# Gate and up projections of two gated layers in seven block products instead of eight

### Which function is being tuned?

```python
# M, with h2 = rmsnorm(h)
mlp = silu(h2 @ gate_w.T) * (h2 @ up_w.T) @ down_w.T
# F
up = xf @ W_up.T
gate = silu(xf @ W_gate.T)
y = (gate * up) @ W_down.T
```

### Which lines change?

For all tiles of M and F but the first two of each layer (21 tiles), the 2x2 blocks (gate and up features by two halves of the depth) times (even and odd token tiles) are computed as seven block products in place of eight. GpSimd forms three weight sums for each tile (`sums`) and splits them and the weights; VectorE forms four sums of the tokens (`x_sums`, `x_third`, `x_fourth`) and their low parts once in each layer, while the first two tiles run in the old form. The products of a tile accumulate on top of each other in PSUM, with ScalarE copying banks between them and VectorE adding. M now has blocks of 4, 3, 3 and 4 tiles, F of 3, 4 and 4. The first token tiles of a down phase are split in two parts (all but the last feature tile, then that), over three staging buffers. The loops are written out in place of hardware loops. The core of the diff:

```diff
 def plan():
-    blocks = [Block("M", 0, 6, False), Block("M", 6, 4, False), Block("M", 10, 4, True),
-              Block("F", 0, 6, False), Block("F", 6, 5, True),
+    blocks = [Block("M", 0, 4, False), Block("M", 4, 3, False), Block("M", 7, 3, False), Block("M", 10, 4, True),
+              Block("F", 0, 3, False), Block("F", 3, 4, False), Block("F", 7, 4, True),
               Block("A", 0, 0, True, attention=True),
               Block("E", 0, 4, False), Block("E", 4, 4, True)]
...
+        if b.seven:
+            early += 3
+            for tile in range(b.first + b.straight, b.first + b.tiles):
+                u = Unit(len(units), b, tile, tile == b.first + b.tiles - 1)
+                u.bank = (b.first + b.tiles - 1 - tile) % 2
+                u.former = sets[u.bank]
+                sets[u.bank] = u
+                units.append(u)
+                b.units.append(u)
...
+BANKS = ((0, 1, 2), (4, 5, 3))
...
+            def lo_sums(layer, tile):
+                s = tile % 2
+                pool.wait_ge(S[f"ux_hi{s}"], seven_use(layer, tile) + 1)
+                pool.tensor_tensor(ux_lo[s][:, :, :, :].rearrange("p a k n -> p a (k n)"), rx[s][:, :, :],
+                                   ux_hi[s][:, :, :, :].rearrange("p a k n -> p a (k n)").bitcast(F32), ALU.subtract
+                                   ).then_inc(S[f"ux_lo{s}"], 1)
...
+            def sums(layer, tile):
+                s = tile % 2
+                w = raw[s][:, :].rearrange("p (a n) -> p a n", a=4)
+                wait(pool, f"raw_in{s}", 16 * (use(layer, tile) + 1))
+                wait(pool, f"ux_lo{s}", seven_use(layer, tile))
+                step(pool.tensor_tensor(rx[s][:, 0, :], w[:, 2, :], w[:, 3, :], ALU.add))
+                step(pool.tensor_tensor(rx[s][:, 1, :], rx[s][:, 0, :], w[:, 0, :], ALU.subtract))
+                pool.tensor_tensor(w[:, 2, :], w[:, 0, :], w[:, 2, :], ALU.subtract).then_inc(S[f"sums{s}"], 1)
+                pool.tensor_tensor(rx[s][:, 2, :], w[:, 1, :], rx[s][:, 1, :], ALU.subtract
+                                   ).then_inc(S[f"sums{s}"], 1)
...
+                for u in b.units:
+                    first = u.at == b.straight
+                    freed, own = heir(b.layer, u.tile - 1), heir(b.layer, u.tile)
+                    if not first:
+                        lo_up(*freed)
+                    if u.last:
+                        for v in range(3):
+                            stage_lo(b, v, v, "early")
+                    if not first and sevens(*freed):
+                        lo_sums(*freed)
+                    if not first and not u.last:
+                        prepare(*own)
+                if b.layer == "E":
...
+                if b.seven:
+                    for u in range(3):
+                        stage_lo(b, u, u, "late")
+                    last = b.units[-1]
+                    for tile in range(3, NT):
+                        stage_lo(b, tile, tile % 3)
+                        if b.layer == "F" and b.final and tile in (4, 6):
+                            mix_rest(tile // 2 - 2)
...
+                        if len(b.units) > 1:
+                            prepare(*heir(b.layer, last.tile))
+                        rest_of(*heir(b.layer, last.tile))
+                        prepare(*heir(b.layer, last.tile + 1))
...
+            def sum_hi(b, i):
+                wait(act, f"xs_sum{i}", 1 + (b.layer == "F"))
+                if i == 4:
+                    copy(halves(xT_hi, 0, 1), halves(part4, 0, 1), "xs_hi_done4")
+                else:
+                    copy(xs_hi[i - 1][:, :, :], part[i - 1][:, :, :], f"xs_hi_done{i}")
...
+                if b.seven:
+                    sum_hi(b, 1)
...
+                if b.seven:
+                    sum_hi(b, 2)
+                    sum_hi(b, 3)
+                activate(b, last + 1, 1)
...
+            def unit(b, u):
+                first = u.at == b.straight
+                b0, b1, b2 = BANKS[u.bank]
+                freed = heir(b.layer, u.tile - 1)
+                act.wait_ge(S["m1_mm"], u.index + 1)
+                if b.straight:
+                    wait(act, "h_done", b.group1)
+                copy(gate_even[u.bank][:, :], bank[b0][:, :], "top_done")
+                if not first:
+                    wait(act, "m4_mm", u.index)
+                    hi_up(*freed)
+                act.wait_ge(S["m5_mm"], u.index + 1)
+                if u.former is not None:
+                    act.wait_ge(S["odd_done"], u.former.index + 1)
+                copy(up_odd[u.bank][:, :], bank[b2][:, :], "fifth_done")
+                if first and b.straight:
+                    sum_hi(b, 4)
+                if not first:
+                    hi_sums(*freed)
+                if u.last:
+                    if b.straight:
+                        wait(act, "h_done", b.group1)
+                    for v in range(3):
+                        stage_h(b, v, v, "early")
+                act.wait_ge(S["m6_mm"], u.index + 1)
+                copy(gate_odd[u.bank][:, :], bank[b0][:, :], "second_done")
+                act.wait_ge(S["c11_done"], u.index + 1)
+                act.activation(gate_even[u.bank][:, :], gate_even[u.bank][:, :], ACT.Silu).then_inc(S["g11_done"], 1)
+                if u.at % 2 == 0:
+                    hi_down(b, u.at // 2)
+                act.wait_ge(S["c12_done"], u.index + 1)
+                act.activation(gate_odd[u.bank][:, :], gate_odd[u.bank][:, :], ACT.Silu).then_inc(S["g12_done"], 1)
+                if u.last:
+                    for v in range(3):
+                        stage_h(b, v, v, "late")
             act.preload_act_table(ACT.Silu)
...
+            def x_sums(b):
+                one, two, other = quarters(part[0][:, :, :]), quarters(part[1][:, :, :]), quarters(rest[0][:, :, :])
+                dve.wait_ge(S["xT_lo_done"], b.norm0)
+                dve.tensor_tensor(one, f32(halves(xT_hi, 0, 1)), f32(halves(xT_hi, 0, 0)), ALU.subtract)
+                link(dve.tensor_tensor(other, f32(halves(xT_lo, 0, 1)), f32(halves(xT_lo, 0, 0)), ALU.subtract))
+                dve.tensor_tensor(one, one, other, ALU.add).then_inc(S["xs_sum1"], 1)
+                wait(dve, "xs_sum1", 1 + (b.layer == "F"))
+                link(dve.tensor_tensor(two, f32(halves(xT_hi, 1, 1)), one, ALU.subtract))
+                dve.tensor_tensor(two, two, f32(halves(xT_lo, 1, 1)), ALU.add).then_inc(S["xs_sum2"], 1)
+            def x_third(b):
+                three, other = quarters(part[2][:, :, :]), quarters(rest[2][:, :, :])
+                dve.tensor_tensor(three, f32(halves(xT_hi, 1, 1)), f32(halves(xT_hi, 0, 1)), ALU.subtract)
+                link(dve.tensor_tensor(other, f32(halves(xT_lo, 1, 1)), f32(halves(xT_lo, 0, 1)), ALU.subtract))
+                dve.tensor_tensor(three, three, other, ALU.add).then_inc(S["xs_sum3"], 1)
+            def lo_first(layer, tile):
+                s = tile % 2
+                dve.wait_ge(S[f"w_hi{s}"], use(layer, tile) + 1)
+                dve.tensor_tensor(up_lo[s][:, :, :, :], raw[s][:, :].rearrange("p (a k n) -> p a k n", a=2, k=KD),
+                                  up_hi[s][:, :, :, :].bitcast(F32), ALU.subtract).then_inc(S[f"w_lo{s}"], 1)
+                dve.wait_ge(S[f"ux_hi{s}"], seven_use(layer, tile) + 1)
+                dve.tensor_tensor(ux_lo[s][:, :, :, :].rearrange("p a k n -> p a (k n)"), rx[s][:, :, :],
+                                  ux_hi[s][:, :, :, :].rearrange("p a k n -> p a (k n)").bitcast(F32), ALU.subtract
+                                  ).then_inc(S[f"ux_lo{s}"], 1)
+            def x_fourth(b):
+                wait(dve, "up_mm", b.group1)
+                wait(dve, "xs_sum3", 1 + (b.layer == "F"))
+                four, other = halves(part4, 0, 1), halves(rest4, 0, 1)
+                wait(dve, "xs_lo_done2", 1 + (b.layer == "F"))
+                dve.tensor_tensor(four, f32(halves(xT_hi, 1, 0)), quarters(f32(xs_hi[1][:, :, :])), ALU.subtract)
+                link(dve.tensor_tensor(other, f32(halves(xT_lo, 1, 0)), quarters(f32(xs_lo[1][:, :, :])), ALU.subtract))
+                dve.tensor_tensor(four, four, other, ALU.add).then_inc(S["xs_sum4"], 1)
+            def x_rest(b, i):
+                wait(dve, f"xs_hi_done{i}", 1 + (b.layer == "F"))
+                if i == 4:
+                    dve.tensor_tensor(halves(xT_lo, 0, 1), halves(part4, 0, 1), f32(halves(xT_hi, 0, 1)), ALU.subtract
+                                      ).then_inc(S["xs_lo_done4"], 1)
+                else:
+                    dve.tensor_tensor(xs_lo[i - 1][:, :, :], part[i - 1][:, :, :], f32(xs_hi[i - 1][:, :, :]),
+                                      ALU.subtract).then_inc(S[f"xs_lo_done{i}"], 1)
...
+                if b.seven:
+                    x_sums(b)
+                    x_third(b)
+                else:
+                    lo_down(b, p)
+                product(b, g + 2, 0, 2 * p, 1)
+                if b.seven:
+                    x_rest(b, 1)
```

(176 more changed lines are left out.)

503 lines of the change are left out of this document (299 added, 204 removed).

### What does the profiler show before the change?

The page is one execution under the profiler, slowest core; times in us unless marked ns, Lnnn a source line. Parts: engine busy times, 40 slices in busy tenths (PEclk is TensorE's granted clock), DMA queues, the critical chain, the costliest instruction groups (busy, mean ns, idle before and its releaser), DMA issues.

```text
span 776.6 us, 9700 instructions
## 1 busy us (share of the span) xinstructions
PE 732.6 (94%) x3232; PEld 576.8 (74%) x3232; DVE 334.7 (43%) x734; ACT 276.9 (36%) x485; POOL 225.5 (29%) x156
## 2 busy tenths in 40 slices
PE   3899999998999999999999999999999999999991
PEld 1577645776788888888887888888878886787771
DVE  5655533798511111121228511112115883543477
ACT  2324406663222311231235422321224765324333
POOL 2200033663022540251243022540225211422341
PEclk9999999999999999999999999999999999999996
DMA  7698102000021200120210012200020001101002
GB/s 272 258 240 193 55 0 81 1 2 1 28 71 64 82 0 28 56 79 1 81 55 26 28 58 78 81 1 27 27 68 27 1 0 55 54 2 27 1 27 81
DMA packets 15665, 45.03 MB, mean 58 GB/s; under 512 B 2064, under 2 KB 2064, under 8 KB 14608
## 3 DMA queue, kind: packets, MB, share of 16 engines
q1 hardware_dynamic: 14768, 38.32, 14.7%
q0 software_dynamic: 864, 6.29, 3.9%
HBM read 42.51 MB, written 2.10 MB: 57 GB/s over the span
## 4 chain that ended last, share of the span: by engine, by line
PE 77%; DVE 11%; DMA 4%; issue 3%; ACT 3%; POOL 1%; SPq 0%; ACTq 0%; DVEq 0%; POOLq 0%
PE bank L1275 23%; PE bank L1277 23%; PE bank L1276 23%; PE bank L1372 4%; DMA raw<-in_w_in 3%; PE bank L1284 2%; DVE xT_lo L920 1%; DVE stat L882 1%; DMA lat_fc<-in_fc 1%; DVE acc L972 1%; PE bank L1312 1%; DVE y L1066 1%; PE bank L1320 1%; POOL rb L464 1%; POOL st_lo L456 1%
## 5 line engine op out<-in xcount | busy, mean ns | idle before, releaser
L1275 PE MATMUL bank<-xT_hi,up_hi 128*128 128x512 f32 x544 | 214.6, 394 | 6.4 <-DVE xT_lo L920 5.5
L1277 PE MATMUL bank<-xT_hi,up_lo 128*128 128x512 f32 x544 | 213.0, 392 | 0.0
L1276 PE MATMUL bank<-xT_lo,up_hi 128*128 128x512 f32 x544 | 212.8, 391 | 0.0
L366 POOL TENSOR_TENSOR up_lo<-raw,up_hi 128x1024 fp32r<-128x1024 f32 (+1 forms) x35 | 74.8, 2140 | 264.0 <-ACT up_hi L505 263.8
L1116 DVE TENSOR_TENSOR hT<-sg,bank 128x512 f32 (+1 forms) x66 | 45.3, 688 | 228.8 <-PE bank L1277 207.4
L456 POOL TENSOR_TENSOR st_lo<-hT,st_hi 128x512 fp32r<-128x512 f32 (+2 forms) x56 | 83.8, 1502 | 153.2 <-ACT st_hi L698 153.1
L1275 PEld LDWEIGHTS bank<-xT_hi,up_hi 128*128 128x128 f32 x544 | 102.9, 189 | 30.3 <-DVE xT_lo L920 4.9
L1277 PEld LDWEIGHTS bank<-xT_hi,up_lo 128*128 128x128 f32 x544 | 102.8, 189 | 21.8
L1276 PEld LDWEIGHTS bank<-xT_lo,up_hi 128*128 128x128 f32 x544 | 102.9, 189 | 21.2 <-issue 0.2
L679 ACT ACTIVATE sg<-bank 128x512 f32<-128x512 f32 x66 | 39.4, 597 | 192.5 <-PE bank L1277 192.5
L1275 PE MATMUL bank<-wd_hi,st_hi 128*128 128x512 f32 x264 | 103.5, 392 | 0.5 <-POOL st_lo L456 0.4
(11 more groups left out here) (166 smaller groups left out, 837.8 us busy)
## 6 DMA issues: line engine op xcount, KB each, us to landing
raw<-in_up_M SPq DMA_DIRECT2D x14, 512.0 KB, 3.3
wps<-in_wp POOLq DMA_DIRECT2D x6, 1024.0 KB, 11.4
raw<-in_up_F SPq DMA_DIRECT2D x11, 512.0 KB, 3.3
raw<-in_down_M SPq DMA_DIRECT2D x7, 512.0 KB, 3.4
raw<-in_w_in SPq DMA_DIRECT2D x5, 512.0 KB, 7.0
raw<-in_down_F SPq DMA_DIRECT2D x5, 512.0 KB, 3.3
xres<-in_x SPq DMA_DIRECT2D x4, 512.0 KB, 7.6
wps<-in_wp SPq DMA_DIRECT2D x1, 2048.0 KB, 9.9
```

Of the source, the lines that this page charges most:

```text
L366: pool.tensor_tensor(dst, src, hi.bitcast(F32), ALU.subtract).then_inc(S[f"w_lo{slot}"], 1)
L1275: pe.matmul(out, s_hi, m_hi, start=first, stop=False)
L1276: pe.matmul(out, s_hi, m_lo, start=False, stop=False)
L1277: return pe.matmul(out, s_lo, m_hi, start=False, stop=last)
```

### What were the times without the change?

| | |
|---|---|
| median of 3 runs | 778.91 us (776.64 to 780.16) |
| the profiled execution, its own time | 778.54 us |
| its span in the trace | 776.6 us |
| TensorE matmuls busy | 732.6 us, 94% of the span, 3232 instructions |
| VectorE busy | 334.7 us, 43% |
| ScalarE busy | 276.9 us, 36% |
| GpSimd busy | 225.5 us, 29% |
| mean granted TensorE clock | 0.986 of full speed |
| TensorE's share of the chain that ended last | 77% |

### What was expected?

The prediction took TensorE to bound the gated layers: 778.9 us, less 28.6 for removed matmuls, plus 13 for layer openings and 4 for down phases and block ends, gave 767 us, 8 in 10 between 754 and 783.

### What happened to the run time?

The kernel now needs 3.1% more time.

The changed kernel took 802.35 us (median of four runs, 801.28 to 803.81) beside 778.75 us for the kernel before on the same chip: a ratio of 1.0307, with a 95% interval of 1.0277 to 1.0337. It is 23.6 us slower, where 767 us was forecast.

The account below looks back on a forecast made before the run.

Parts of the forecast that it names:

- the openings: Start of layers M and F: TensorE waits for VectorE's token sums and splits, 6.5 us each, 13 us added.
- the saving: Over 21 tiles, 48 matmuls become 42 in each: 126 fewer at 0.227 us, about 28.6 us removed.
- the steady tiles: Tiles of 9.5 us in M and F: the other engines' loads fit, so TensorE's pace is kept.
- strongest way to slower: GpSimd's weight sums and splits miss every tile by 1.5 us; with openings 32 us more, 799 us; chance of slower 0.15.
- about 16 us: Each layer's opening: VectorE's time from the last `xT_lo` to the fourth product, with some eight 1024-wide operations of 1.22 us.
- the block ends: Two more down phases and seven block ends, last tile passing VectorE, ScalarE and GpSimd: perhaps 0.6 us each, 4 us.

### Why the kernel became slower and the prediction was wrong

**The main cause.** The seven products saved what they should, and work that the change put on VectorE and GpSimd at the edges of the layers and blocks took more back. Summed over TensorE's matmuls, the excess over its own pace of 0.227 us grew by 50.4 us in four kinds of place: 10.3 us and 10.5 us in the openings of M and F (where the token sums are formed and the first tile in seven products starts), 15.8 us in the down phases of the three blocks of three tiles, and 13.8 us at the end of F. With the token sums formed from the high parts alone (a shorter computation than the full one), GpSimd's work at the end of F reordered and the unneeded wait for the down split taken away, all at once, the kernel took 772.27 us, 0.9943 of the kernel before, where the change as it stands took 1.0307.

**Right: the saving and the steady tiles.** The prediction took 126 matmuls at 0.227 us, 28.6 us, and expected the other engines to keep up within a tile. TensorE has exactly 126 instructions fewer, and in the steady tiles its starts stay 0.22 to 0.23 us apart with no wait. So the strongest way to slower that it named, GpSimd missing each tile's weights by 1.5 us and a time of 799 us, did not occur; that the time of 802.35 us lies near this number is chance.

**Wrong in size: the openings, 13 us forecast, 20.8 us measured.** The prediction put VectorE's work from the last `xT_lo` to its fourth product into `hT`, for which TensorE waits, at "about 16 us", and that step failed. VectorE took 22.2 us for it in M (205.2 to 227.4) and 18.9 us in F (447.3 to 466.2). The operations were priced at 1.22 us each as if VectorE were alone. While GpSimd worked beside it, most of the 1024-wide token sums took 1.65 us in M; in F, with GpSimd idle, the same sums took 1.22 us. Later, beside GpSimd's splits, a 768-wide split took 3.13 us and a 1024-wide one 2.82 us in both layers; with GpSimd's splits narrowed in F they took 0.97 and 1.25 us. The load of each engine had been added up for itself, and the two taken as independent.

The Trainium skill, "SBUF — State Buffer", section "Who interferes with whom", says that VectorE and GpSimd hold one pair of SBUF ports by an exclusive lock, and that a VectorE instruction with two SBUF inputs contends with a GpSimd instruction that reads SBUF. The traces agree: VectorE's slow operations end when GpSimd's running one ends or about one operation of their own after it, GpSimd's 256-wide sums took 1.6 to 1.8 us beside VectorE's token sums and 0.74 us alone, and VectorE's additions and products with a PSUM bank as one input kept their 0.68 us. At the end of F an operation with a single SBUF input was held as well, so two inputs are not the only case here: a 128x2 `TENSOR_SCALAR` took 2.32 us beside a GpSimd split.

The length of the work matters as well as the lock. Dropping seven of eleven sum operations in each opening brought back 9.9 us; cutting GpSimd's two splits in F's opening to a few columns brought no clear gain (798.52 us, ratio 1.0276), since the wait moved to the next item of VectorE's and ScalarE's queues.

**Wrong: the block ends, 4 us forecast, 15.8 us measured in three of the seven.** The prediction followed the last tile of `hT` through VectorE, ScalarE and GpSimd and found 0.6 us at each end. It overlooked that TensorE also waits, ahead of the early parts of the down phase (those that leave out the last tile), for the down weights of the whole block, and that in a block of three tiles the third tile's down split stands in VectorE's queue behind the last unit's products. TensorE waited 2.1, 2.1 and 2.7 us there. With the early parts no longer waiting for it, the two down phases in M lost 2.5 us where they had lost 10.2 us, and 7.5 us of the kernel's loss came back.

**Missed: the end of F, 13.8 us.** The prediction put it at nothing, without a reason. GpSimd now splits the attention's matrix between its token splits, just when VectorE computes the normalisation: a 128x2 operation of 0.16 us took 2.32 us, and TensorE waited 3.8 us for the normalised tokens. The attention's first copies then stood behind a weight split in GpSimd's queue, 4.3 us more. With GpSimd's splits of the matrix behind its token splits, and the weight split behind the first copies, 6.6 us came back.

**The clock.** Low-clock stretches (1.2 GHz in place of 2.4) came after the long waits: nine between the start and the end of the kernel where there had been one, and the mean clock fell from 0.986 to 0.968. Such a stretch is part of the excess counted above, and not all of it costs time. In the openings, filling the waits with idle matmuls kept the clock at full speed and the time did not fall (802.9 us, ratio 1.033), because VectorE's chain was later than TensorE either way. In the down phases of the three-tile blocks the excess had 1.4 to 1.8 us of slow matmuls in each, which went together with the waits; no run takes one without the other there.

**What stays open.** With all three edits together 2.5 and 3.8 us of waiting remained in the openings of M and F for ScalarE's bank copy, behind its copy of the fourth token sum. That copy itself waited 4.4 and 4.7 us for VectorE, whose down split and fourth sum ahead of it took 3.42 and 2.85 us in F beside GpSimd's splits, and 1.21 us each where GpSimd was idle. A changed order there was not tried, nor a form of the token sums that keeps the low parts at less VectorE work. So it is not shown that the full computation gets faster than before in seven products.

### What carries over to other kernels?

Price work moved to VectorE and GpSimd by where it runs, not by each engine's share of the span: here the splits and sums that read SBUF on both engines at once took turns, and even a tiny operation waited for the whole of the other engine's. When the bounding engine loses work evenly but gains waits at edges, count the edges first: here 28.6 us saved over 21 tiles was outweighed by 50.4 us at six places. A wait on a counter that covers more than the next step needs (all down weights, for a product that uses two tiles of them) is worth splitting early: that one edit brought back 7.5 us.

### What did the runs show of the hardware that was not expected?

- The slowing between VectorE and GpSimd does not scale with size: a VectorE operation on 128x2 integers lasted 2.32 us beside a 2.41 us GpSimd split, and 0.17 us when that split ran at another time.
- It works both ways: GpSimd's 256-wide sums took 0.74 us alone and 1.6 to 1.8 us between VectorE's token sums, most of them 1.65 us, each engine in turn.
- Keeping TensorE's clock at full speed through a wait (from 0.91 to 1.00 in M's opening, 0.84 to 1.00 in F's) gained no time where TensorE was not the last to finish.
